# GpSimd weighs six own states instead of four, its C rows loaded into xc

## The diff under test

The states in POOL_C become 0, 2, 4, 7, 10 and 13. The buffer Cb of four rows goes; the six rows lie in the six rows of `xc` that belong to the three chunks ahead of the own one (three chunks of two halves), and a row's load waits until GpSimd has made u of that chunk, which reads it. `more_c` and `pb_more` are not made with these numbers (six rows, P_RING of 2).

```diff
-POOL_C = (0, 5, 11, 13)
+POOL_C = (0, 2, 4, 7, 10, 13)
...
-        Cb = sb("Cb", [P, len(POOL_C), CH])
+        in_xc = xc[:, 0:OWN].rearrange("p c h t -> p (c h) t")
+        more_c = sb("more_c", [P, len(POOL_C) - OWN * DH, CH]) if len(POOL_C) > OWN * DH else None
+        pb_more = sb("pb_more", [P, DH, CH]) if P_RING == 3 else None
...
+        def weighed(n):
+            return pb_more[:] if n % P_RING == 2 else pb[:, n % P_RING]
+
+        def c_row(i):
+
+            return in_xc[:, i] if i < OWN * DH else more_c[:, i - OWN * DH]
...
                 sp.wait_ge(bc_stored[OWN], 16)
-                sp.dma_start(Cb[:, i], bc_own[N + n:N + n + 1, :].partition_broadcast(P)).then_inc(c_loaded[i], 16)
+                if i < OWN * DH:
+                    sp.wait_ge(u_made[i // DH], DH)
+                sp.dma_start(c_row(i), bc_own[N + n:N + n + 1, :].partition_broadcast(P)).then_inc(c_loaded[i], 16)
...
-                g.tensor_tensor(pb[:, n % P_RING], hb[:, n % H_RING], Cb[:, i].unsqueeze(1).broadcast_to([P, DH, CH]),
+                g.tensor_tensor(weighed(n), hb[:, n % H_RING], c_row(i).unsqueeze(1).broadcast_to([P, DH, CH]),
                                 ALU.mult).then_inc(weighted_p, 1)
```

More of the change, by code:

```diff
@@ L35 @@
 ROWS = 2
+POOL_C_MAX = 8
 H_RING, P_RING = 3, 2
@@ L238, in build @@
         hb = xin[:, 0:OWN].rearrange("p c k d -> p (c k d)").rearrange("p (i h t) -> p i h t", i=H_RING, h=DH)
-        pb = xn[:].rearrange("p c k d -> p (c k d)").rearrange("p (i h t) -> p i h t", i=P_RING, h=DH)
+        pb = xn[:].rearrange("p c k d -> p (c k d)").rearrange("p (i h t) -> p i h t", i=2, h=DH)
         u_flat = u[:].rearrange("p h t -> p (h t)")
@@ L1146, in weigh @@
                 c = [k for k in range(N) if k not in POOL_C].index(n)
-                v.tensor_tensor(pb[:, n % P_RING, :, part], hb[:, n % H_RING, :, part],
+                v.tensor_tensor(weighed(n)[:, :, part], hb[:, n % H_RING, :, part],
                                 wk[:, 2 + c % 2, part].unsqueeze(1).broadcast_to([P, DH, part.stop - part.start]),
@@ L1432, in sum_state @@
                         for i in range(part.start * 2 // CH, part.stop * 2 // CH):
-                            last = t.matmul(yacc[:, i, h], ident[:], pb[:, n % P_RING, h, i * CH // 2:(i + 1) * CH // 2],
+                            last = t.matmul(yacc[:, i, h], ident[:], weighed(n)[:, h, i * CH // 2:(i + 1) * CH // 2],
                                             start=(n == 0 and h == 0), stop=False, skip_group_check=True)
```

## What the kernel has to compute

```python
def step(h, inputs):                     # per token
    dt, bt, ct, xt_ = inputs
    decay = jnp.exp(A[None] * dt[:, :, None])
    inp = dt[:, :, None] * xt_[:, :, None] * bt[:, None, :]
    h = decay * h + inp                  # 256 channels x 16 states
    y = jnp.einsum('bdn,bn->bd', h, ct)  # weigh by C, sum over states
    return (h, y)
...
x = x + attn(layernorm(x))               # y * gate, projected
x = x + ffn(layernorm(x))                # top 2 of 8 experts + shared
```

## Baseline

| | before |
|---|---|
| median of 3 runs | 248.17 us (248.06 to 249.7) |
| profiled execution, time / span | 245.97 / 244.2 us |
| VectorE busy, whole span | 187.7 us (77%) |
| TensorE busy | 206.8 us (85%) |
| ScalarE busy | 151.3 us (62%) |
| GpSimd busy | 106.2 us (43%) |
| chain that ended last | TensorE 54%, VectorE 19%, issue 10% |

### Profiler output for the unedited kernel

One profiled execution on the slowest core, in us unless ns is written; L12 is line 12 of the kernel. 1 busy time (PEld: TensorE's weight loads), 2 busy tenths in 40 slices (PEclk: granted clock), 3 DMA queues, 4 the chain that ended last, 5 costly groups with the idle time before them and its releaser, 6 DMA issues.

```text
span 244.2 us, 3349 instructions; the slowest of 8 cores (238.8 to 244.2 us)
## 1 busy us (share of the span) xinstructions
PE 206.8 (85%) x1113; PEld 140.2 (57%) x1113; DVE 187.7 (77%) x339; ACT 151.3 (62%) x234; POOL 106.2 (43%) x77
## 2 busy tenths in 40 slices
PE   8589283999899798779979895986779999999994
PEld 3232131377575773267879774965657756465573
DVE  2885579447988993999598999999999765255754
ACT  2486568697995899778999986243442042362551
POOL 1103200869724078369999659079673001000000
PEclk9999869599999999999999999999999999999999
DMA  5900302169896376532361302301100000000002
GB/s 140 295 6 0 104 35 86 17 86 165 95 150 105 96 106 245 140 118 87 99 172 46 123 7 71 103 0 43 43 3 0 0 0 0 3 0 1 1 3 86
DMA packets 8257, 17.59 MB, mean 72 GB/s; under 512 B 1072, under 2 KB 3632, under 8 KB 8112
## 3 DMA queue, kind: packets, MB, share of 16 engines
q1 hardware_dynamic: 6656, 13.94, 20.5%
q0 software_dynamic: 1152, 3.15, 8.8%
q10 hardware_dynamic: 432, 0.29, 0.5%
HBM read 19.73 MB, written 0.79 MB: 84 GB/s over the span
## 4 chain that ended last, share of the span: by engine, by line
PE 54%; DVE 19%; issue 10%; ACT 7%; DMA 4%; POOL 3%; DVEq 0%; SPq 0%; POOLq 0%; ACTq 0%
PE banks L1407 15%; PE banks L1433 7%; PE banks L1327 5%; DVE xin L1132 5%; PE banks L1337 5%; PE banks L1568 4%; PE banks L1560 4%; DVE xn L1147 3%; DMA Bb<-bc_far 3%; DVE R L997 2%; POOL ring L637 2%; PE banks L1522 2%; PE banks L1515 2%; PE banks L1285 2%; DMA xin<-x 2%
## 5 line engine op out<-in xcount | busy, mean ns | idle before, releaser
L1407 PE MATMUL banks<-diag,uT 128*128 128x128 f32 x496 | 59.5, 277 | 6.1 <-DVE ring L1117 5.1
L1407 PEld LDWEIGHTS banks<-diag,uT 128*128 128x128 f32 x496 | 57.5, 192 | 12.4 <-issue 10.9
L1117 DVE SCALAR_TENSOR_TENSOR ring<-banks,ring 128x1024 f32<-128x1024 f32 x32 | 37.9, 1220 | 7.5 <-ACT ring L859 3.6
L637 POOL TENSOR_TENSOR ring<-u,Bb 128x1024 f32<-128x1024 f32 x12 | 28.4, 2382 | 14.2 <-DVE ring L1114 7.2
L1433 PE MATMUL banks<-xn,ident 128*128 128x256 f32 x128 | 30.1, 381 | 1.8 <-DVE xn L1147 1.6
L1433 PEld LDWEIGHTS banks<-xn,ident 128*128 128x128 f32 x128 | 24.1, 190 | 6.4 <-DVE xn L1147 2.4
L863 ACT ACTIVATE banks<-delta_own,negA 128x512 f32<-128x512 f32 x20 | 13.0, 683 | 23.0 <-DVE xin L1132 23.0
L1114 DVE SCALAR_TENSOR_TENSOR ring<-banks,ring 128x512 f32<-128x512 f32 x32 | 20.5, 682 | 6.3 <-PE banks L1407 3.8
L590 POOL TENSOR_SCALAR_AFFINE_SELECT diag<-BT 128x512 f32<-128x512 f32 (+1 forms) x17 | 14.8, 878 | 20.4 <-ACT BT L773 15.6
L640 POOL TENSOR_TENSOR ring<-u_own,Bb 128x1024 f32<-128x1024 f32 x10 | 23.4, 2356 | 0.0
L1132 DVE TENSOR_TENSOR_SCAN xin<-banks,h_first,ring 128x512 f32<-128x512 f32 (+1 forms) x20 | 23.3, 1211 | 0.0
(11 more groups left out here) (166 smaller groups left out, 348.2 us busy)
## 6 DMA issues: line engine op xcount, KB each, us to landing
Bb<-bc_far SPq DMA_DIRECT2D x8, 512.0 KB, 3.9
wuT<-w_up POOLq DMA_DIRECT2D x4, 384.0 KB, 8.8
wdT<-w_down POOLq DMA_DIRECT2D x4, 384.0 KB, 10.6
Bb<-bc_own SPq DMA_DIRECT2D x3, 512.0 KB, 3.7
xpT<-w_tail SPq DMA_DIRECT2D x1, 1032.0 KB, 9.2
xin<-x SPq DMA_DIRECT2D x2, 512.0 KB, 8.2
Bb<-bc_near SPq DMA_DIRECT2D x2, 512.0 KB, 4.3
Cb<-bc_own SPq DMA_DIRECT2D x4, 256.0 KB, 4.7
```

The source lines that it names most:

```text
L637: g.tensor_tensor(sum_in_sbuf(q), u[:, h, a:b], row, ALU.mult).then_inc(input_pool, 1)
L1117: last = v.scalar_tensor_tensor(out=drop, in0=keep, scalar=1.0, in1=drop, op0=ALU.mult, op1=ALU.mult, accum_out=acc[:, 1, h, n:n + 1])
L1407: last = t.matmul(sum_in_psum(q)[:, col:col + P], uT[:, a // P + k, i * P:(i + 1) * P], diag[:, d % DIAGS, k * P:(k + 1) * P], start=True, ...
```

## Timing with the edit

New time over old: 0.9883, so faster.

| | before | after |
|---|---|---|
| median | 248.12 us (246.05 to 249.7, 4 runs) | 245.43 us (243.8 to 246.06, 4 runs) |
| after / before | | 0.9883, 95% interval 0.9839 to 0.9926 (the two medians alone: 0.9892) |
| profiled execution, time / span | 245.97 / 244.2 us | 246.06 / 244.3 us |

The account below looks back on a forecast made before the run. The prediction took VectorE to bound the own scans; two weighings leaving it, 2 x 1.11 = 2.2 us, should nearly all come off 248.2 us, with GpSimd's 4.7 us in its holes: 246.0 us, range 244.8 to 248.3.

Parts of the forecast that it names:

- VectorE sets the pace there: In the scans of the 16 own states, VectorE was said to bound, busy 10.00 of 10 us in both middle stretches.
- Two weighings at 1.11 us, so 2.2 us: Own scans: two of twelve weighings leave VectorE, each costing 1.11 us from start to start, 2.2 us less.
- The two extra weighings fit into GpSimd's holes of 7.05 and 2.89 us, no scan waits: Own scans: two weighings of 2.35 us, 4.7 us added to GpSimd, fit its idle holes; inputs are ready before their scans.
- the way to the other side: Own scans: GpSimd's weighings hold TensorE's sums and buffers, 4.7 us enter the scans' path: 250.7 us; slower by over 1%: 0.10.
- TensorE's two broadcasts less: Own scans: TensorE drops two broadcasts of C rows; no size was given.
- Two more loads of C rows, a few us ahead of the B rows in the queue, stay hidden: Load queue: two more C row loads stand ahead of the own B rows, a few us expected to be hidden.
- GpSimd's work does not lengthen a scan: Own scans: a state's scans take 2.44 us also where GpSimd is busy 9.91 of 10 us.

## Looking back

### Why the prediction was right

The prediction was 246.0 us, 244.8 to 248.3; 245.43 us was measured, 0.9883 of the time before. That the two totals lie within 0.6 us is in part luck, as four runs of one kernel spread over 2 to 4 us here; the stretch that the change touches is the better judge. The main cause of the gain is that two weighings left VectorE, which works through the own scans without a wait before any scan: that stretch took 53.98 us before and 51.46 after, on all 8 cores, and 2.31 of these 2.52 us lie in VectorE's weighings. With two products of the same size put back on VectorE alone it took 54.50 us and the whole kernel 0.998 of the time before.

- *VectorE sets the pace there.* Right. It is busy 10.00 of 10 us in the middle of the scans before and after, and the two products put back cost 3.03 us on it and 3.04 us in the stretch.
- *Two weighings at 1.11 us, so 2.2 us.* Right in kind, mis-sized by 0.3 us: the two took 1.12 us each from start to start, the eight that stay became shorter by 0.07 us together, and a wait of VectorE for TensorE before the weighing of state 14, which the prediction did not count, became 0.20 us shorter. Together with 0.01 us behind it, that is the 2.52 us. The 2.7 us between the medians, and the ratio's interval of 0.9839 to 0.9926, agree with 2.52 us, 1.0% of 248.12. The measured ratio is a gain of over 1%, to which the prediction gave 0.33, and 0.57 to one within 1%; the interval holds both sides of that bound.
- *The two extra weighings fit into GpSimd's holes of 7.05 and 2.89 us, no scan waits.* Right in the outcome, though the first hole took both. The prediction had GpSimd weigh state 2 from 150.1 to 152.5 us; it did so from 151.90 to 154.24 on a core whose scans began 1.79 us later, thus at 150.1 by the times of the kernel before. It pushed GpSimd's next work into the hole of 7.05 us, in which the weighing of state 4 lies as well; the hole of 2.89 us at the end was not used and is now 3.38. That fit depends on the choice of states: with the first six states in the place of the spread six, the same number of weighings, the stretch took 60.0 us and the one run 255.07. That is close to the way to the other side that the prediction named (late weighings on GpSimd hold up TensorE's sums and through them the scans, 250.7 us), with two things it had not named: scans waited for the buffers of scanned states, and TensorE's granted clock fell (0.80 in a window of 5 us).
- *TensorE's two broadcasts less.* Put down without a price, and rightly: with two broadcasts put back, for other states than those that lost theirs, the stretch stayed at 51.46 us, and in the kernel before VectorE waited for TensorE only 0.33 us in the scans.
- *Two more loads of C rows, a few us ahead of the B rows in the queue, stay hidden.* Right, and there was less to hide: the six take 3.88 us to issue where four took 1.74 (core 0), but the first B row behind them leaves 7.70 us after the store of the rows in both kernels (core 0). The stretch from that store to `h_first`, the sum that opens the scans, is 20.70 us as before. The new place of the rows, with GpSimd at its old four states, left the kernel at 0.999 of its time.
- *GpSimd's work does not lengthen a scan.* Right: 2.44 us in a window in which GpSimd is busy 10.00 of 10 us. The Trainium skill, "SBUF — State Buffer", section "Who interferes with whom", says that a VectorE instruction with at most one input in SBUF, outside its modes that use two ports, does not contend with GpSimd. The trace agrees: beside its first value, one number per channel, a scan reads one operand in SBUF and one in PSUM, a weighing the scanned state in SBUF and the C row in PSUM, and they keep 2.44 and 1.19 us.

### What to carry to other kernels

Work taken off an engine that is busy without a pause was worth its start-to-start time there, though the engine that took it needs twice as long, as that engine had holes at the right places: count the holes state by state, and follow the buffers that hold the results, not only the sums of busy time. Spread such work so that each piece is done before its buffer is wanted again; six pieces in a row made the stretch 6.0 us longer than it was with four, where six spread ones made it 2.5 us shorter. When executions differ by more than the change is worth, cut the span at instructions that both traces have, and compare the one stretch that the change touches on all cores.

### What the runs showed of the hardware that was not expected

A product on VectorE with both inputs in SBUF, put between the scans while GpSimd worked, took 1.82 and 1.35 us instead of the weighing's 1.19 with its row from PSUM, and GpSimd's next product took longer too. That was in the kernel with two products put back on VectorE, which read their C rows in SBUF. GpSimd's timeline of it, core 0:

```profile
154.76 2.35 POOL L664 TENSOR_TENSOR xn<-xin,xc 128x1024 f32<-128x1024 f32 x1
157.07 5.67 POOL L655 TENSOR_TENSOR ring<-u_own,Bb 128x1024 f32<-128x1024 f32 x2
...
174.65 2.36 POOL L664 TENSOR_TENSOR xn<-xin,xc 128x1024 f32<-128x1024 f32 x1
176.96 3.35 POOL L655 TENSOR_TENSOR ring<-u_own,Bb 128x1024 f32<-128x1024 f32 x1
```

The first VectorE product started at 156.37 (the second at 176.74), while GpSimd's weighing ran to 157.11; 156.37 + 1.82 is 158.19, about 1.1 us after that end. GpSimd's two inputs that begin at 157.07 take 5.67 us where two took 4.68 after the change, 0.99 longer. The second pair reads the same way: the VectorE product ends 1.08 us after GpSimd's weighing (178.09 and 177.01), and the GpSimd product behind it takes 3.35 us where one takes 2.36. Each seems to have waited for the other's instruction to end. Two inputs in SBUF alone do not make the product longer: in the kernel before, core 0, VectorE made inputs of the same size from SBUF at 100.19 and 102.47 us, with GpSimd idle from 100.07 to 105.62, and they took 1.22 and 1.21 us:

```profile
102.47 1.21 DVE L1103 TENSOR_TENSOR ring<-u,Bb 128x1024 f32<-128x1024 f32 x1
105.62 4.90 POOL L637 TENSOR_TENSOR ring<-u,Bb 128x1024 f32<-128x1024 f32 x2 [5.55 <-DMA Bb<-bc_far]
```

The Trainium skill, "SBUF — State Buffer", section "Who interferes with whom", says that a VectorE instruction with two inputs in SBUF contends with a GpSimd instruction that reads SBUF. Its section "SBUF: two separate sides" says that whichever of the two starts first gets the shared ports for the whole instruction. These rows agree with both. By the times measured above, moving VectorE's C rows from PSUM into SBUF would probably not be free in this kernel; no run here tried it by itself.
